# Moving the expert layer's tasks of each sequence to their own places on every engine, and its gate products of the third sequence to GpSimd

## The chip, the cores and the metric

The kernel runs on one core of one Trainium2 chip. The metric is the device time of one execution in microseconds (us); the time before is the median of three executions. One further execution was taken by the hardware profiler, and all rows of the trace come from it.

## The reference, cut to what matters

```python
def reference(x, ctx, ...):                      # x [4,256,256], ctx [4,256,128], all f32
    x = x + ssm(ctx, layernorm(x), ...)          # a Mamba block on ctx, gated by silu(layernorm(x))
    x = x + moe(layernorm(x), ...)
    return x

def ssm(hidden, z, ...):
    u = silu(causal_conv4(in_proj_w @ hidden) + conv_b)        # 256 channels x 256 steps, 4 sequences
    dt_lo, B, C = split(x_proj_w @ u)                          # 8, 16, 16 rows
    delta = softplus(dt_proj_w @ dt_lo + dt_proj_b)
    state = state * exp(delta * A[n]) + delta * u * B[n]       # a scan over time, for 16 states n
    y = sum_n state[n] * C[n] + D * u
    return (y * silu(z)).T

def moe(xf, ...):                                # 1024 tokens, 8 experts, top 2, D = 256, H = 128
    gates = softmax over the two largest of xf @ gate_w
    h = gelu(xf @ w1[e] + b1[e]);  out_e = h @ w2[e] + b2[e]
    return sum_e gates[:, e] * out_e + gelu(xf @ shared_w1 + shared_b1) @ shared_w2 + shared_b2
```

## The kernel before, in words

A group is one of the four sequences (G = 4, counted 0 to 3 in the code; "third group" is g = 2, "last group" g = 3). The scan works on units: 16 states of each group, so 64 units, each a tile of 128 partitions by 512 (two blocks of channels, 256 steps of time). The loop variable k on every engine is a step of two units, so that the scan takes k = 0 to 31, eight steps to a group. In a step VectorE forms two drives (L859), then two scans (L868); between and behind the scans lie the positions 0, 1 and 2 of the step, in which extra work may stand. GpSimd multiplies each scan's result by C (hc_product, L329), TensorE transposes and adds that product into a PSUM bank (sum_n, L1227), and ScalarE makes the decays (decay_exp, L665) ahead of the scan, as far as a function `ahead(k)` lets it. SyncE spreads the rows of B and C over the partitions, for each step. Rings couple the engines: 6 scan results, 5 products, 12 decays, 4 buffers each for B and C.

When the 16 units of a group are done, its tokens go through the expert layer, beside the scan of the next group. The tasks of a group, in the order of the data: finish_y (L886, y times silu(z)), residual (L908), norm (L915, L918) on VectorE; token_rstd (L438 to L443) on GpSimd; norm_scale (L613) on ScalarE; transpose_xf (L1247) on TensorE; xfT_out (L655), subtract_high (L1255), xfT_low (L649), a split of the tokens in two parts for exact products; logits and transpose_logits on TensorE with logits_out (L620) between them; top2 (L955 onward), pick, gate on VectorE with gate_shares (L459 to L467) on GpSimd; transpose_gates on TensorE and gatesT_out (L627) on ScalarE, which also writes the gate rows to HBM. spread_gates (L387) on SyncE brings them back as four tiles, spread over the partitions. The hidden layer comes in five pairs p = 0 to 4, of which pair 0 is the shared expert: up(g, p) is 12 matmuls (L1131 to L1133), gelu(g, p) two activations (L639), gating(g, p) for p = 1 to 4 one product of 128x512 by the gate tile, and down(g, p) is 8 matmuls (L1317). biases(g) is 4 matmuls (L1337), total(g) (L934) adds the result to x. For groups 0 and 1 gating stands on GpSimd (L486), for the third on VectorE (L926); `GP = 2` says so. The last group has no gating: its expert outputs are added with the gate as a scalar, by mix(e) on VectorE (L949), after down.

The last group has nothing to hide behind: what stands on the engines after the last scan (k = 31) is called the tail below. There VectorE finishes the last group's y in two halves (finish_tile, L896 to L902), and GpSimd does tile_rstd for each half.

What sets the order is a table written by hand for each engine: in step k = 8(g+1) + r, at position 0, 1 or 2, a task is issued. Engines run in order, and a task that waits for a semaphore holds all that is queued behind it. Steps of k over 31 have no scan, so they only give the order of what is left. Before, groups 0 and 1 share one table (`ffn`), and the third and the last have one each (`ffn_third`, `ffn_last`). The loop goes on for FFN steps after the scan; these cost nothing by themselves. Set-up tasks of groups 1 to 3 (convolve, project, dt_project, the silu and softplus passes) stand in a table `setup` in the first steps.

## Time and profile before

| | us |
|---|---|
| median of 3 executions | 186.48 (185.84 to 188.11) |
| the profiled execution's own time | 187.66 |
| its span in the trace | 185.7 |
| VectorE busy in the span | 157.7 (85%) |
| TensorE busy | 152.5 (82%) |
| ScalarE busy | 117.8 (63%) |
| GpSimd busy | 116.2 (63%) |

The span is what the rows below cover, from its first to its last instruction; 1.96 us of the execution lie around it. PE is TensorE, PEld its weight loads, DVE VectorE, ACT ScalarE, POOL GpSimd, SP SyncE; a q behind a name is the engine's instruction queue, where DMAs are issued.

### The profile page before, as it was taken

What the parts mean: (1) busy time and instruction counts of PE and PEld (TensorE: products, weight loads), DVE (VectorE), ACT (ScalarE), POOL (GpSimd) and SP (SyncE); (2) the same over time, 40 slices, a digit from 0 to 9 for tenths busy, and PEclk for the clock granted to TensorE, in tenths of its full rate; (3) what the DMA queues carried; (4) which work ended last, traced back from release to release, by engine and by line L of the source; (5) the groups of instructions that cost most, each with busy time, mean ns of one, the idle gap of its engine ahead of it and who ended that gap; (6) DMA issues with size and microseconds to landing.
All of it is one profiled execution on the core that took longest, in us unless ns stands there. A gap on an engine that the chain in (4) does not pass through costs nothing. (4 is left out here: it accounts for less than half of the span.)

```text
span 185.7 us, 3043 instructions
## 1 busy us (share of the span) xinstructions
PE 152.5 (82%) x939; PEld 129.7 (70%) x939; DVE 157.7 (85%) x281; ACT 117.8 (63%) x250; POOL 116.2 (63%) x137
## 2 busy tenths in 40 slices
PE   5999940979777359799987898549979979999993
PEld 4869940666446349698965698439868967898982
DVE  5866999999999999999999999999995988011565
ACT  3357999985599968947997552992285145524040
POOL 2030499988866298888979997379999823200400
PEclk9999997599955857999999999979999999999999
DMA  4993998324554307529540750796331035010001
GB/s 101 285 274 102 208 355 312 102 81 143 191 177 130 113 8 215 180 100 301 161 173 10 214 174 23 191 263 203 121 113 59 4 98 186 0 32 28 0 0 58
DMA packets 19474, 25.48 MB, mean 137 GB/s; under 512 B 2730, under 2 KB 9858, under 8 KB 19458
## 3 DMA queue, kind: packets, MB, share of 16 engines
q1 hardware_dynamic: 18868, 25.08, 43.6%
q10 hardware_dynamic: 590, 0.21, 0.5%
q8 instruction: 7, 0.11, 0.3%
q14 instruction: 9, 0.07, 0.1%
HBM read 24.08 MB, written 1.20 MB: 136 GB/s over the span
## 5 line engine op out<-in xcount | busy, mean ns | idle before, releaser
L329 POOL TENSOR_TENSOR hc<-hst,c_bc 128x512 f32<-128x512 f32 x63 | 80.5, 1304 | 16.0 <-DVE hst L868 15.6
L868 DVE TENSOR_TENSOR_SCAN hst<-decay,bank 128x512 f32<-128x512 f32 x64 | 75.1, 1205 | 0.0
L665 ACT ACTIVATE decay<-delta,aneg 128x255 f32<-128x255 f32 x128 | 52.0, 493 | 2.2 <-DVE delta L837 2.2
L1227 PE MATMUL bank<-ident,hc 128*128 128x128 f32 x256 | 39.9, 301 | 5.2 <-POOL hc L329 4.7
L1317 PE MATMUL bank<-w_dn,hid 128*128 128x256 f32 x160 | 39.0, 394 | 4.5 <-POOL hid L486 4.5
L859 DVE TENSOR_TENSOR bank<-bank,b_bc 128x512 f32<-128x512 f32 x64 | 40.9, 684 | 0.1
L1227 PEld LDWEIGHTS bank<-ident,hc 128*128 128x128 f32 x256 | 32.8, 155 | 10.1 <-POOL hc L329 7.1
L1317 PEld LDWEIGHTS bank<-w_dn,hid 128*128 128x128 f32 x160 | 30.4, 197 | 10.2 <-POOL hid L486 5.3
L639 ACT ACTIVATE hid<-bank,cols 128x256 f32<-128x256 f32 x40 | 16.6, 469 | 16.0 <-PE bank L1133 15.6
L1131 PE MATMUL bank<-xfT,w_ups 128*128 128x256 f32 x80 | 24.1, 302 | 0.0
L1133 PE MATMUL bank<-xfT,w_ups 128*128 128x256 f32 x80 | 22.6, 282 | 0.0
L1132 PE MATMUL bank<-xfT,w_ups 128*128 128x256 f32 x80 | 22.5, 281 | 0.0
L1131 PEld LDWEIGHTS bank<-xfT,w_ups 128*128 128x128 f32 x80 | 15.1, 188 | 0.3
L1132 PEld LDWEIGHTS bank<-xfT,w_ups 128*128 128x128 f32 x80 | 15.2, 190 | 0.1
L1133 PEld LDWEIGHTS bank<-xfT,w_ups 128*128 128x128 f32 x80 | 15.0, 187 | 0.0
L486 POOL TENSOR_TENSOR hid<-hid,w_up 128x512 f32<-128x512 f32 x8 | 10.0, 1272 | 4.3 <-DMA w_up<-gate_hbm 4.2
L613 ACT ACTIVATE ctx_nat<-x,nnmr,nrstd 128x256 f32<-128x256 f32 x8 | 4.5, 592 | 11.0 <-POOL nnmr L443 11.0
L1131 PE MATMUL bank<-ctxT,w_tapsT 128*128 128x256 f32 x32 | 10.0, 312 | 0.0
L1132 PE MATMUL bank<-ctxT,w_tapsT 128*128 128x256 f32 x32 | 9.6, 299 | 0.0
L1133 PE MATMUL bank<-ctxT,w_tapsT 128*128 128x256 f32 x32 | 9.5, 298 | 0.0
L1127 PE MATMUL bank<-ident,sz 128*128 128x128 f32 x16 | 3.0, 316 | 7.7 <-ACT sz L565 6.6
L934 DVE TENSOR_TENSOR x<-x,bank 128x512 f32<-128x512 f32 x4 | 2.7, 675 | 7.2 <-PE bank L1317 6.0
(134 smaller groups left out, 212.7 us busy)
## 6 DMA issues: line engine op xcount, KB each, us to landing
c_bc<-bc_hbm SPq DMA_DIRECT2D x32, 256.0 KB, 3.4
b_bc<-bc_hbm SPq DMA_DIRECT2D x31, 256.0 KB, 3.6
w_up<-gate_hbm SPq DMA_DIRECT2D x12, 256.0 KB, 3.8
x<-in_x_dram SPq DMA_DIRECT2D x2, 512.0 KB, 5.0
w_up<-in_L_ffn_w_dram SPq DMA_DIRECT2D x2, 512.0 KB, 5.2
w_dn<-in_L_ffn_w_dram SPq DMA_DIRECT2D x1, 1024.0 KB, 8.9
out_dram<-x SPq DMA_DIRECT2D x8, 128.0 KB, 2.2
ctx_nat<-in_ctx_dram SPq DMA_DIRECT2D x2, 128.0 KB, 2.5
```

The costliest lines, as they stand in the source:

```text
L329: return engine.tensor_tensor(chunked(hc[:, i % NP, :]), chunked(hst[:, i % NH, :]), both(c_bc[:, i // 2 % NC, i % 2, :]), ALU.mult)
L486: nc.gpsimd.tensor_tensor(hid32[:, p, :], hid32[:, p, :], gate_bc[:, p - 1], ALU.mult).then_inc(s_gatp, 1)
L613: nc.scalar.activation(xf[:, t, :], x[:, a, :], ACT.Identity, scale=nrstd[:, a:a + 1], bias=nnmr[:, a:a + 1]).then_inc(s_xf, 1)
L639: last = nc.scalar.activation(hid32[:, p, h * GW:(h + 1) * GW], up_out(g, p)[:, h * GW:(h + 1) * GW], ACT.Gelu, bias=b1T[:, j:j + 1])
L665: nc.scalar.activation(decay[:, i % NA, c, 1:L], delta[:, g, c, 1:L], ACT.Exp, scale=aneg[:, c, n:n + 1]).then_inc(s_decay, 1)
L859: nc.vector.tensor_tensor(chunked(p_dbu[i % 2][:]), chunked(p_du[:]), both(b_bc[:, i // 2 % NB, i % 2, :]), ALU.mult).then_inc(s_dbu, 1)
L868: nc.vector.tensor_tensor_scan(hst[:, i % NH], decay[:, i % NA].rearrange("p c l -> p (c l)"), p_dbu[i % 2][:], 0.0, ALU.mult, ALU.add).th ...
L1131: nc.tensor.matmul(o, left[0], right[0], start=start, stop=False, skip_group_check=shared)
L1132: nc.tensor.matmul(o, left[0], right[1], start=False, stop=False, skip_group_check=shared)
L1133: return nc.tensor.matmul(o, left[1], right[0], start=False, stop=stop, skip_group_check=shared)
L1227: last = nc.tensor.matmul(p_sum[:, t * D + c * P:t * D + (c + 1) * P], hc[:, i % NP, c * L + t * P:c * L + (t + 1) * P], ident[:], is_tran ...
L1317: last = nc.tensor.matmul(o, hid32[:, p, col:col + P], w_dn[:, j, :], start=(t == 0 and h == 0 and p == 0) or (own and (t == 0 or e == NE ...
```

## The change

Each group has a table of its own on every engine, and all places are new. GpSimd does gating for the third group too. Its core, engine by engine ("k" and "r" as above; a place is (r, position)):

```diff
-        GP = 2
+        ON_POOL = ((1, 2, 3, 4), (1, 2, 3, 4), (1, 2, 3, 4))
 def gated(g, p):
-            return (s_gatp, g * (PAIR - 1) + p) if g < GP else (s_gat, (g - GP) * (PAIR - 1) + p)
+            on_pool = p in ON_POOL[g]
+            count = sum((q in ON_POOL[h]) == on_pool for h in range(g + 1) for q in range(1, PAIR) if (h, q) <= (g, p))
+            return (s_gatp if on_pool else s_gat, count)
-        FFN = 59
+        FFN = 161
@@ SyncE
-                    if k == (g + 1) * STEPS + 10:
+                    if k == (g + 1) * STEPS + (9, 8, 9)[g]:
                         spread_gates(g)
@@ GpSimd
 ffn_first:   token_rstd r=1; gate_shares r=5 -> 4; gating 1,2,3 r=7, gating 4 r=10 (were 1,2 r=7; 3,4 r=9)
 ffn_second:  token_rstd r=1 -> 0; gate_shares 5 -> 3; gating 1,2,3,4 r=7 (were 1,2 r=7; 3,4 r=9)
 ffn_third:   token_rstd 1 -> 0; gate_shares 5 -> 4
+                if r == 9:
+                    gating(g, 1)
+                if r == 14:
+                    gating(g, 2)
+                if r == 26:
+                    gating(g, 3)
+                if r == 39:
+                    gating(g, 4)
 ffn_last:    tile_rstd(0) r=8 -> 22, tile_rstd(1) 9 -> 24, gate_shares 51 -> 65
 setup:       z_rstd(1), up_low(0), up_low(1) k=0; up_low(2) k=5; up_low(3) k=7
@@ ScalarE
 ffn_first:   norm_scale, xfT_out, xfT_low r=1; logits_out, gelu 0,1 r=2; gelu 2,3,4 r=3; gatesT_out r=4
 ffn_second:  norm_scale, xfT_out, xfT_low, logits_out r=2; gelu 0 r=3; gelu 1, gatesT_out r=4; gelu 2,3,4 r=6
 ffn_third:   norm_scale r=1 (was 0); xfT_out 2; xfT_low 3; logits_out, gelu 0,1,2, gatesT_out, gelu 3 r=4; gelu 4 r=6
 ffn_last:    norm_scale, xfT_out, table load, xfT_low, gelu 0, logits_out, gelu 1,2, gelu 3, gatesT_out, gelu 4
-                limit = DS * sum(k >= first for first in (0, 8, 12, 16))
+                limit = DS * sum(k >= first for first in (0, 8, 8, 16))
-                load, back = (3, 7) if k < (G - 1) * STEPS else (4, 7)
+                load, back = ((2, 7), (3, 7), (3, 6))[min(k // STEPS, G - 1) - 1]
 setup:       silus, rows_out(1), dt_rows(1), dt_rows(2) k=1 (silus was k=2); softplus(1), softplus(2) k=7 (were 4 and 8)
@@ VectorE
             def gating(g, p):
-                if g < GP:
-                    return
 (gating is no longer called: the four calls of ffn_third are gone)
 ffn_first:   finish_y (0,2), residual (1,1), norm (1,2), top2 (5,0), pick, gate (6,0), total (14,0)
 ffn_second:  finish_y (0,2), residual (1,0), norm (1,1), top2 (4,2), pick (5,0), gate (5,1), total (12,1)
              (both were: finish_y (1,0), residual (1,2), norm (2,2), top2 (6,0), pick (6,1), gate (6,2), total (15,1))
 ffn_third:   finish_y (0,2), residual, norm (1,0), top2 (5,0), pick (5,1), gate (5,2), total (31,2)
              (were: (1,1), (2,0), (2,2), (6,0), (6,1), (7,0), (19,0))
 ffn_last:    the same tasks in the same order, finish_tile(0), finish_tile(1), top2, pick, gate, mix ..., at new r
 setup:       up_high (0,1), (1,0), (3,1), (5,2) (were (0,2), (1,2) twice, (3,0)); softplus_end(2) (7,1) (was (12,0))
@@ TensorE
 ffn_third:   transpose_xf (1,2), subtract_high (3,0), up 0, logits (4,0), transpose_logits (5,0), up 1,2,3 (5,1),
              transpose_gates (5,2), down 0 (6,0), up 4, biases (7,0), down 1 (11,2), down 2 (30,1), down 3 (37,2),
              down 4 (47,1)
              (were: (2,2), (4,0), up 0 (4,2), logits (5,0), (5,1), up 1 (6,1), up 2 (6,2), up 3, transpose_gates (7,0),
              up 4, down 0, biases (8,2), down 1 (9,1), down 2 (10,0), down 3 (13,0), down 4 (19,1))
 ffn_last:    transpose_xf, subtract_high (38,1), logits (39,2), up 0, up 1, down 0, transpose_logits, down 1, up 2, up 3,
              down 2, transpose_gates, up 4, biases, down 3, down 4
 ffn_first, ffn_second: all but down 4 of the first group one to three steps earlier, or in the same step
 setup:       project(1) (0,0), project(2) (1,1), dt_project(1) (2,0), transpose_sz (2,1), (2,2) twice, (6,1)
```

In steps of k this puts the third group's (7,0) into step 31, ahead of the last four sums (sum_n of units 60 to 63), where up 4 and biases now are; its (8,2) of before is in step 32, behind them. In the tail TensorE's order is now: down 1, down 2, down 3 of the third group, transpose_xf and subtract_high of the last, down 4 of the third, logits of the last, and then as listed. GpSimd's is gating 1, 2, 3, tile_rstd(0), tile_rstd(1), gating 4, gate_shares.

## Rows read from the trace of the kernel before

**Rows 1.** The page: the chain that ended last, by line.
```profile
PE bank L1317 10%; PE bank L1133 2%; PE bank L1131 2%; PE bank L1132 2%; PE bank L1337 1%; DVE hst L868 1%; DVE hc L329 0%; PE bank L1227 0%; DVEq L66 0%; PE bank L1247 0%; PE bank L1127 0%; PE bank L1255 0%; DVE x L949 0%
```

**Rows 2.** Stretches: length, busy of PE, PEld, DVE, ACT, POOL; PEclk, DMA, GB/s.
```profile
116.00:151.00 35.00, 28.39 (x185) 24.77 (x183) 32.63 (x54) 20.67 (x46) 28.47 (x29) 0.95 0.43 127
151.00:186.00 35.00, 31.24 (x179) 26.66 (x179) 15.21 (x43) 10.46 (x20) 5.21 (x13) 1.00 0.16 53
```

**Rows 3.** Timeline, VectorE, end of the scan: start, us, what, idle before.
```profile
135.83 1.27 DVE L859 TENSOR_TENSOR bank<-bank,b_bc 128x512 f32<-128x512 f32 x2
...
139.25 1.27 DVE L859 TENSOR_TENSOR bank<-bank,b_bc 128x512 f32<-128x512 f32 x2
142.66 0.17 DVE L955 COPY lg<-bank 128x16 f32<-128x16 f32 x1 [2.14 <-PE bank L1127]
...
150.52 0.69 DVE L329 TENSOR_TENSOR hc<-hst,c_bc 128x512 f32<-128x512 f32 x1
151.96 0.43 DVE L896 TENSOR_TENSOR bank<-bank,sz 128x256 f32<-128x256 f32 x1 [0.75 <-PE bank L1227]
```

**Rows 4.** The chain that ended last, in order of time: start, us, what.
```profile
151.27 0.65 PE bank L1227 x4
151.92 0.13 PE bank L1131
...
153.37 1.73 PE bank L1317 x8
155.10 1.06 PE bank L1337 x4
...
182.53 0.14 DVE x L949
```

**Rows 5.** Groups of instructions by line: busy us, mean ns, idle before.
```profile
L486 POOL TENSOR_TENSOR hid<-hid,w_up 128x512 f32<-128x512 f32 x8 | 10.0, 1272 | 4.3 <-DMA w_up<-gate_hbm 4.2
...
L926 DVE TENSOR_TENSOR hid<-hid,w_up 128x512 f32<-128x512 f32 x4 | 2.7, 688 | 0.5 <-DMA w_up<-gate_hbm 0.5
```

**Rows 6.** Timeline, GpSimd: second group's gating, third's and last's rstd.
```profile
121.99 2.50 POOL L486 TENSOR_TENSOR hid<-hid,w_up 128x512 f32<-128x512 f32 x2 [4.24 <-DMA w_up<-gate_hbm]
...
131.94 0.22 POOL L438 TENSOR_SCALAR nrstd<-nmv 128x2 f32<-128x2 f32 x1
...
148.80 1.27 POOL L329 TENSOR_TENSOR hc<-hst,c_bc 128x512 f32<-128x512 f32 x1 [0.69 <-DVE hst L868]
153.62 0.67 POOL L438 TENSOR_SCALAR nrstd<-nmv 128x1 f32<-128x1 f32 x1 [3.54 <-DVE nmv L902]
...
155.20 0.21 POOL L443 TENSOR_TENSOR nnmr<-nnmr,nrstd 128x1 f32<-128x1 f32 x1
```

**Rows 7.** Timeline, the third group's gate rows: ScalarE, SyncE, VectorE.
```profile
148.65 0.36 ACT L627 COPY gatesT<-bank 9x256 f32<-9x256 f32 x1 [2.68 <-PE bank L1127]
...
150.36 1.75 SPq L387 DMA_DIRECT2D w_up<-gate_hbm  x4
...
154.67 1.37 DVE L926 TENSOR_TENSOR hid<-hid,w_up 128x512 f32<-128x512 f32 x2 [0.47 <-DMA w_up<-gate_hbm]
```

**Rows 8.** Timeline, the last group's norm: ScalarE.
```profile
155.56 0.60 ACT L613 ACTIVATE ctx_nat<-x,nnmr,nrstd 128x256 f32<-128x256 f32 x1
...
161.24 0.59 ACT L655 CAST xfT<-bank 128x512 fp32r<-128x512 f32 x1
```

**Rows 9.** Timeline, VectorE, the first group: its norm and a later drive.
```profile
63.89 0.30 DVE L918 BATCH_NORM_AGGREGATE nmv<-nstat 128x2 f32<-128x6 f32 x2
...
71.55 1.28 DVE L859 TENSOR_TENSOR bank<-bank,b_bc 128x512 f32<-128x512 f32 x2
```

**Rows 10.** Timeline, TensorE, the first group: transpose_xf and transpose_logits.
```profile
67.21 1.09 PE L1247 MATMUL bank<-ident,ctx_nat 128*128 128x128 f32 x4 [5.14 <-ACT ctx_nat L613]
...
75.67 0.29 PE L1127 MATMUL bank<-ident,lgT 8*128 8x8 f32 x2 [1.16 <-ACT lgT L620]
```

**Rows 11.** The stretch around that transpose_xf; columns as in rows 2.
```profile
66.00:68.00 2.00, 0.79 (x4) 0.68 (x5) 2.00 (x3) 1.56 (x3) 2.00 (x2) 0.50 0.00 0
```

More of the change, by code:

```diff
@@ L533, in _ @@
                 setup(k)
-                for g in range(G - 2):
-                    ffn(g, k - (g + 1) * STEPS)
+                ffn_first(k - STEPS)
+                ffn_second(k - 2 * STEPS)
                 ffn_third(k - (G - 1) * STEPS)
@@ L666, in decay_exp, with ffn_first, ffn_second @@
                                          scale=aneg[:, c, n:n + 1]).then_inc(s_decay, 1)
-            def ffn(g, r):
+            def ffn_first(r):
+                g = 0
+                if r == 1:
+                    norm_scale(g)
+                    xfT_out(g)
+                    xfT_low(g)
+                if r == 2:
+                    logits_out(g)
+                    nc.scalar.preload_act_table_set("gelu_and_others")
+                    gelu(g, 0)
+                    gelu(g, 1)
+                if r == 3:
+                    gelu(g, 2)
+                    gelu(g, 3)
+                    gelu(g, 4)
+                if r == 4:
+                    gatesT_out(g)
+                if r == 7:
+                    nc.scalar.preload_act_table_set("natural_log_exp_and_others")
+            def ffn_second(r):
+                g = 1
                 if r == 2:
@@ L779, in _ @@
                 setup(k)
-                for g in range(G - 2):
-                    ffn(g, k - (g + 1) * STEPS)
+                ffn_first(k - STEPS)
+                ffn_second(k - 2 * STEPS)
                 ffn_third(k - (G - 1) * STEPS)
@@ L1031, in setup, with ffn_first, ffn_second @@
                     drive_factor(3)
-            def ffn(g, r, at):
+            def ffn_first(r, at):
+                g = 0
+                if (r, at) == (0, 2):
+                    finish_y(g)
+                if (r, at) == (1, 1):
+                    residual(g)
+                if (r, at) == (1, 2):
+                    norm(g)
+                if (r, at) == (5, 0):
+                    top2(g)
+                if (r, at) == (6, 0):
+                    pick(g)
+                    gate(g)
+                if (r, at) == (14, 0):
+                    total(g)
+            def ffn_second(r, at):
+                g = 1
+                if (r, at) == (0, 2):
+                    finish_y(g)
                 if (r, at) == (1, 0):
-                    finish_y(g)
-                if (r, at) == (1, 2):
                     residual(g)
-                if (r, at) == (2, 2):
+                if (r, at) == (1, 1):
                     norm(g)
-                if (r, at) == (6, 0):
+                if (r, at) == (4, 2):
                     top2(g)
-                if (r, at) == (6, 1):
+                if (r, at) == (5, 0):
                     pick(g)
-                if (r, at) == (6, 2):
+                if (r, at) == (5, 1):
                     gate(g)
-                if (r, at) == (15, 1):
+                if (r, at) == (12, 1):
                     total(g)
@@ L1102, in extras @@
                 setup(k, at)
-                for g in range(G - 2):
-                    ffn(g, k - (g + 1) * STEPS, at)
+                ffn_first(k - STEPS, at)
+                ffn_second(k - 2 * STEPS, at)
                 ffn_third(k - (G - 1) * STEPS, at)
@@ L1367, in ffn @@
                     down(g, 2)
-                if (r, at) == (10, 2):
-                    biases(g)
+                if (r, at) == (9, 1):
                     down(g, 3)
@@ L1459, in extras @@
                 setup(k, at)
-                for g in range(G - 2):
-                    ffn(g, k - (g + 1) * STEPS, at)
+                ffn_first(k - STEPS, at)
+                ffn_second(k - 2 * STEPS, at)
                 ffn_third(k - (G - 1) * STEPS, at)
```

333 lines of the change are left out of this document (181 added, 152 removed).

## The prediction

> **What bounds the kernel now.** I read the chain first. It is TensorE almost alone: matmuls of down, up and biases [rows 1]. In order of time it begins with the sum of the last unit at 151.27, and from there TensorE's pieces touch each other down to VectorE's last mix at 182.53 [rows 4]. So the tail is 30.6 us of TensorE work without a hole, from 151.92, where the last sum ends, to 182.53. The stretches say the same: from 151 to 186 TensorE is busy 31.2 of 35 us, VectorE 15.2, GpSimd 5.2 [rows 2]. What starts that tail is the scan, and the scan is VectorE's: from 116 to 151 it is busy 32.6 of 35 us. In the timeline a step without extras takes 139.25 - 135.83 = 3.42 us, back to back, and its one hole is 2.14 us at 142.66, where the third group's top2 waits for transpose_logits [rows 3]. While VectorE is full, TensorE is not: 28.4 busy of 35, at a mean clock of 0.95 [rows 2]. Two things can therefore shorten the kernel: an earlier end of the scan, and TensorE work taken out of the tail into the 6.6 us that it has free before.
>
> **The third group's top2 comes unheld.** VectorE's work in the scan is the same before and after: no task is added, and all that moved stays inside it. Only its holes count. top2 waited because the group's norm was late. GpSimd began token_rstd at 131.94 [rows 6], though VectorE was through before, since the multiplying for the second group stood ahead of it, itself begun only at 121.99 after 4.24 us of waiting for gate rows [rows 6]. SyncE now issues those rows at k = 24 and no longer at 26, behind the stores of step 25, and the second group's gates are made about 1.3 steps, 4.5 us, earlier. So that wait should be gone, and the rows must come through within 4 us of slack. I put the four multiplies at 4 x 1.27 = 5.1 us from the end of unit 47's product (117.7), the next two products at 2.5, and token_rstd at 125.3 to 126.9. norm_scale, transpose_xf and the split then go through some 6 us before they did. top2 moves one step (3.4 us) earlier; I find transpose_logits done near 135.5 and top2 due near 138.1. Removed: 2.14 us. Bounds: 0, if another link of that chain takes it back, to 2.14, which is all that VectorE idles there.
>
> **TensorE work leaves the tail.** Up 4, down 0 and biases of the third group stood behind the last sum: 12 matmuls from 151.92 to 153.37 (1.45 us), 8 matmuls 1.73, 4 matmuls 1.06 [rows 4]. They now stand in steps 30 and 31. Together 4.24 us. What hides them is the 6.6 us free before. Adding up from the second group's down 1 at 119.1 all that is left (downs 7, sums of 16 units 7, five ups 7.2, down 0, biases, the small ones 3) I get 27.4 us, to end at 146.5 against 149.2, when the last product is ready; with the waits I walked through, it just fits, within 0.1 us. If it doesn't, the last sums slip; between 0 and 2.6 us of the 4.24 would come back. I take 0.1.
>
> **What is late next in the tail.** Call E the end of the last sum. Before, TensorE had 4.24 us more to do while VectorE, GpSimd and ScalarE prepared the last group's tokens; that cover is gone, and gating is added to GpSimd's queue. By rows: the last product on GpSimd (148.80, 1.27) ended 1.85 us ahead of E [rows 6]. Three multiplies of 1.27 [rows 5] end at E + 1.95. Behind them in the queue stand tile_rstd(0) and (1), each 155.41 - 153.62 = 1.8 us [rows 6]: E + 3.75 and E + 5.55; VectorE's halves are ready at E + 1.65 and E + 3.2, so only GpSimd's queue counts. norm_scale 0.60 [rows 8] gives E + 6.15. TensorE runs down 1, 2, 3 (3 x 1.73) until E + 5.2 and is idle for 1.0. Then the transposes (0.3), and xfT_out 0.59 [rows 8] with its semaphores, which nothing covers: idle 0.7. The table load before xfT_low is hidden by down 4. New idle 1.8 us in all. Bounds: 0, if the halves overlap better than I have it, and 3.9, if nothing of rstd and xfT is covered (the two rstds and the load that I hid, less what down 3 and down 4 still cover). I take 1.8, the walk by rows. From the last group's logits on, the order of tasks leaves each a matmul block to hide it, and TensorE is as dense as before: 18.4 us to the end. VectorE's four multiplies (0.69 each [rows 5]) were hidden before; taking them away gives nothing by itself.
>
> A rule of the Trainium skill speaks against this move: "GPSIMD Engine Reference", section "Engine selection", gives elementwise products on a tile to VectorE and calls GpSimd about twice as slow with two inputs. The rows agree on the ratio, 1272 against 688 ns, 1.85 [rows 5]. If the engine's own speed decided here, the sum would be worse by 2.3 us; the rival below works that out from rows.
>
> **The gate rows of the third group.** They were copied at 148.65, issued by SyncE at 150.36, and VectorE's second multiply still waited for its tile until 154.67 [rows 7]: 6.0 us from copy to second tile. Now gate stands at the end of step 29, near 142, and the copy at 142.4, so that the tiles lie there at about 148 to 148.5; the first multiply could begin at 148.6 at the earliest. Nothing is charged. If they come later, all of GpSimd's queue slips, the rstds too.
>
> **The first group's top2 is pulled forward.** It goes from step 14 to 13, and its norm ahead by half a step. Before, from the end of the norm (64.2) to the end of transpose_logits (75.96) it took 11.8 us [rows 9, 10]. Now VectorE's norm ends near 61.5 and the drives of step 13, behind which top2 stands, end near 72.8 (the drives at 71.55 plus 1.27 [rows 9]): 11.3 us. TensorE ran at half speed there: granted clock 0.50, 1.2 GHz, from 66 to 68, after 5.14 us of idle [rows 10, 11]. Now up 0 comes ahead of logits and up 1 ahead of transpose_logits; at half clock both double (1.45 more each). Against that, two table loads and a softplus have left ScalarE's part of the chain. Bounds of the stall: 0 and 1.8; I take 0.5.
>
> **Set-up.** silus moves from k = 2 to 1, projections and softplus forward. VectorE had no hole there. The nearest margin I find is unit 8's decay, ready near 35.6 against a scan at 36.8, since silus (8.9 us with its two table loads) now stands ahead of decays 8 to 11. Charged 0, bound 1 us.
>
> **Sum.** 2.14 + 4.24 - 0.1 - 1.8 - 0.5 = 4.0 us. The span goes from 185.7 to 181.7, the profiled execution from 187.66 to 183.7. It lay 1.18 above the median, so for the median I take 186.48 - 4.0 = 182.5.
>
> **The rivals.**
> - *Dense tail.* The rstds hide and no stall comes: 2.14 + 4.24 = 6.4, giving 180.1. For it: the rows before show no hole in the tail. Against it: GpSimd's queue as worked out.
> - *The pulled tasks stall.* top2 of the first group waits its 1.8 and the packed TensorE passes 1 us of its work on to the tail: 4.0 - 1.3 - 0.9 = 1.8, giving 184.7. For it: half clock in just this stretch. If only GpSimd's speed decides (4 x (1272 - 688) ns = 2.3 us on the path, because TensorE waits for each product), it ends near the same, 184.8. Against that: three downs take 5.2 us, three multiplies 3.8.
> - *The gate rows come late, and GpSimd's queue passes it on (slower).* The place is gating 1 in the tail. If the tile comes as it did before, at about E + 1.6 for the first, three multiplies end at E + 5.6, the rstds at E + 9.2, transposes and split at E + 11.3, where down 4 still stands ahead of logits; E + 13 and 18.4 more is 31.4 against 30.6 before: 0.8 us slower, 187.3, with no gain at the end of the scan. It decides from the moment at which the last product leaves GpSimd, E - 1.85: a first tile later than that costs each us once, and some 3 us of delay with the hole of 2.14 us back make it slower than before. For it: a queue held by its first waiter, as for 4.24 us at 121.99. Against it: gate is 5 us earlier.
> - *The change doesn't do what it says.* VectorE never gated inside the scan, so "VectorE gates nothing" frees nothing on the path; what counts is the new places. If these moved nothing either, the time would be 186.5.
>
> **How the numbers follow.** Forecast 0.53; dense tail 0.12; stalls 0.22; late rows 0.06; nothing 0.07. The range, from the dense tail to below the late rows: 180.3 to 186.0; the forecast's own is 181.2 to 183.9. A measurement of this kernel can tell about 2% from no change. Faster by over 2% means under 182.75: half of the forecast and all of the dense tail, rounded up, 0.48. Slower by over 2% (190.2) needs late rows and a stall in the scan together: 0.03. Within: 0.49.
>
> **What would show it.** Right: no hole of VectorE at the third group's top2; the last scan about 2 us earlier; TensorE's up 4, down 0 and biases of the third group ahead of the last sum; two holes of 1.0 and 0.7 us around the last group's transposes, the first put down to ScalarE's norm behind GpSimd. Wrong: a new hole of VectorE ahead of top2 in the first group over 1 us, GpSimd waiting for gate rows in the tail, the last sum late by TensorE's backlog, or half clock in the tail.

## The result, and the profile after

Taken beside 18 executions of the kernel before (median 188.56 us), 18 executions of the kernel after have a median of 185.56 us. Their ratio is 0.9862, with a 95% interval of 0.9823 to 0.9902: 1.4%, or 2.6 us, faster. (Ratios, here and below, compare only the executions within 1.5% of the fastest of their kernel, so this one isn't the quotient of the two medians, 0.984.) The forecast was 4.0 us less than the 186.48 of the first three executions; 185.56 is 0.9 below that figure, which turned out to be low for this kernel. The profiled execution took 186.47 us with a span of 184.3 us, 1.4 less than before's. One pair of profiles doesn't carry the last microsecond: when the scan begins differs from execution to execution, with the arrival of the inputs (VectorE's first product of delta and u starts at 17.74 before, at 18.20 after, and between 15.90 and 19.13 in the experiments). So I count in two pieces: the scan, from that first product to VectorE's last product (L329 before, L331 after), and the tail, from the last product to the end of the span.

| | scan | tail |
|---|---|---|
| before | 150.52 - 17.74 = 132.78 | 185.7 - 150.52 = 35.18 |
| after | 151.57 - 18.20 = 133.37 | 184.3 - 151.57 = 32.73 |

The tail is 2.45 us shorter, where the sum had 4.24 - 1.8 = 2.44. The scan is 0.59 longer, where the sum had it 1.5 shorter. The page of the kernel after (parts 1, 2 and 4: busy time, the clock by slices, the chain) has busy time much as before, and quite another chain:

```profile
PE 156.8 (85%) x939; PEld 131.2 (71%) x939; DVE 154.6 (84%) x277; ACT 115.6 (63%) x248; POOL 120.9 (66%) x141
...
PEclk9999999855995556999999999999999999999999
...
PE 36%; ACT 27%; issue 12%; DVE 12%; POOL 9%; DMA 1%; ACTq 1%; DVEq 1%; SPq 0%; POOLq 0%
ACT decay L684 16%; DVE hst L903 7%; PE bank L1267 6%; PE bank L1357 6%; PE bank L1171 5%; PE bank L1173 5%; PE bank L1172 5%; POOL hc L331 4%; PE bank L1167 4%; POOL hid L487 2%; PE bank L1240 2%; DVE bank L894 2%; ACT sz L584 2%; PE bank L1287 1%; DMA ctx_nat<-in_ctx_dram 1%
```

Before, the chain was the tail's matmuls [rows 1]. After, it goes on back through the holes of the scan, through the first group's logits and ScalarE's decays. The slices of PEclk say when: the digits 5 and 6 stand at about 37 to 46 and 55 to 74 us.

VectorE's timeline after (start, us, line, idle before) shows where the scan lost its gain:

```profile
48.91 0.69 DVE L872 SCALAR_TENSOR_TENSOR delta<-bank,sp 128x512 f32<-128x512 f32 x1 [0.38 <-ACT sp L624]
...
50.65 1.46 DVE L882 TENSOR_TENSOR bank<-delta,u 128x512 f32<-128x512 f32 x1
...
75.11 0.18 DVE L988 COPY lg<-bank 128x16 f32<-128x16 f32 x1 [2.52 <-PE bank L1167]
...
139.75 1.27 DVE L894 TENSOR_TENSOR bank<-bank,b_bc 128x512 f32<-128x512 f32 x2
140.93 0.16 DVE L988 COPY lg<-bank 128x16 f32<-128x16 f32 x1
...
151.57 0.69 DVE L331 TENSOR_TENSOR hc<-hst,c_bc 128x512 f32<-128x512 f32 x1
153.01 0.43 DVE L931 TENSOR_TENSOR bank<-bank,sz 128x256 f32<-128x256 f32 x1 [0.75 <-PE bank L1267]
```

The hole of 2.14 us at the third group's top2 [rows 3] is gone: at 140.93 the copy follows the drives with nothing between. A hole of 2.52 us stands in its place at the first group's top2, 66 us earlier. The stretch from first to last product as one row (length, busy of PE, PEld, DVE, ACT, POOL, clock, DMA), first of the kernel before:

```profile
17.74:150.52 132.78, 105.75 (x680) 90.35 (x678) 130.07 (x197) 98.53 (x216) 107.98 (x106) 0.90 0.49 153
```

and then of the kernel after:

```profile
18.20:151.57 133.37, 113.10 (x699) 94.40 (x698) 129.36 (x197) 98.83 (x217) 107.91 (x106) 0.90 0.52 160
```

VectorE is 0.7 us less busy and 1.3 us more idle (2.7 before, 4.0 after). TensorE has 7.4 us more busy time there; 4.2 of it is the work moved in; the other 3.2 I can't split by rows.

The tail after, on TensorE, from the last sums to the last group's split:

```profile
151.77 1.20 PE L1267 MATMUL bank<-ident,hc 128*128 128x128 f32 x8 [0.51 <-POOL hc L331]
153.44 5.45 PE L1357 MATMUL bank<-w_dn,hid 128*128 128x256 f32 x24 [0.47 <-POOL hid L487]
158.73 0.38 PE L1287 MATMUL bank<-ident,ctx_nat 128*128 128x128 f32 x2
159.39 0.44 PE L1287 MATMUL bank<-ident,ctx_nat 128*128 128x128 f32 x2 [0.28 <-ACT ctx_nat L632]
160.50 0.50 PE L1295 MATMUL bank<-xfT,minus_ident 128*128 128x512 f32 x1 [0.68 <-ACT xfT L674]
```

Up 4, down 0 and biases of the third group no longer stand there [rows 4]; the three downs come first, and after them the two holes that were forecast. GpSimd's timeline of the same stretch shows what makes the holes of 0.47 and 0.28:

```profile
150.45 1.27 POOL L331 TENSOR_TENSOR hc<-hst,c_bc 128x512 f32<-128x512 f32 x1 [0.90 <-DVE hst L903]
151.68 4.18 POOL L487 TENSOR_TENSOR hid<-hid,w_up 128x512 f32<-128x512 f32 x3
155.94 0.23 POOL L440 TENSOR_SCALAR nrstd<-nmv 128x1 f32<-128x1 f32 x1
...
158.51 0.19 POOL L445 TENSOR_TENSOR nnmr<-nnmr,nrstd 128x1 f32<-128x1 f32 x1
158.65 1.27 POOL L487 TENSOR_TENSOR hid<-hid,w_up 128x512 f32<-128x512 f32 x1
```

GpSimd waits for no gate rows [rows 7]; its three multiplies take 4.18, not 3 x 1.27 [rows 5].

### The profile page after: what moved, and what is told of

Read it like the earlier page. It is cut to its first block, busy times and chain, and to the rows that moved or that the text cites. A ratio compares the mean times of both kernels' runs of the same rounds, so it can differ in the third digit from the quotient of the medians.

```text
span 184.3 us, 3041 instructions
## 1 busy us (share of the span) xinstructions
PE 156.8 (85%) x939; PEld 131.2 (71%) x939; DVE 154.6 (84%) x277; ACT 115.6 (63%) x248; POOL 120.9 (66%) x141
## 4 chain that ended last, share of the span: by engine, by line
PE 36%; ACT 27%; issue 12%; DVE 12%; POOL 9%; DMA 1%; ACTq 1%; DVEq 1%; SPq 0%; POOLq 0%
ACT decay L684 16%; DVE hst L903 7%; PE bank L1267 6%; PE bank L1357 6%; PE bank L1171 5%; PE bank L1173 5%; PE bank L1172 5%; POOL hc L331 4%; PE bank L1167 4%; POOL hid L487 2%; PE bank L1240 2%; DVE bank L894 2%; ACT sz L584 2%; PE bank L1287 1%; DMA ctx_nat<-in_ctx_dram 1%
## 5 line engine op out<-in xcount | busy, mean ns | idle before, releaser
L331 POOL TENSOR_TENSOR hc<-hst,c_bc 128x512 f32<-128x512 f32 x63 | 80.7, 1303 | 20.8 <-DVE hst L903 15.3
L1267 PE MATMUL bank<-ident,hc 128*128 128x128 f32 x256 | 41.9, 303 | 7.7 <-POOL hc L331 7.7
L1357 PE MATMUL bank<-w_dn,hid 128*128 128x256 f32 x160 | 37.6, 384 | 2.5 <-POOL hid L487 1.6
L1357 PEld LDWEIGHTS bank<-w_dn,hid 128*128 128x128 f32 x160 | 29.4, 190 | 7.6 <-POOL hid L487 2.3
L1171 PE MATMUL bank<-xfT,w_ups 128*128 128x256 f32 x80 | 24.3, 304 | 0.0
L1173 PE MATMUL bank<-xfT,w_ups 128*128 128x256 f32 x80 | 23.1, 289 | 0.0
L1172 PE MATMUL bank<-xfT,w_ups 128*128 128x256 f32 x80 | 23.0, 288 | 0.0
L1171 PEld LDWEIGHTS bank<-xfT,w_ups 128*128 128x128 f32 x80 | 15.7, 196 | 0.3 <-ACT xfT L668 0.2
L1172 PEld LDWEIGHTS bank<-xfT,w_ups 128*128 128x128 f32 x80 | 15.7, 197 | 0.0
L1173 PEld LDWEIGHTS bank<-xfT,w_ups 128*128 128x128 f32 x80 | 15.6, 194 | 0.0
L487 POOL TENSOR_TENSOR hid<-hid,w_up 128x512 f32<-128x512 f32 x12 | 15.5, 1311 | 0.0
L1240 PE MATMUL bank<-xdt,dtT 9*128 9x256 f32 x16 | 6.1, 514 | 5.1 <-ACT xdt L604 5.1
L1171 PE MATMUL bank<-ctxT,w_tapsT 128*128 128x256 f32 x32 | 10.2, 320 | 0.0
L1172 PE MATMUL bank<-ctxT,w_tapsT 128*128 128x256 f32 x32 | 9.8, 307 | 0.0
L1173 PE MATMUL bank<-ctxT,w_tapsT 128*128 128x256 f32 x32 | 9.8, 306 | 0.0
```

Source lines behind the costliest of these rows:

```text
L331: return engine.tensor_tensor(chunked(hc[:, i % NP, :]), chunked(hst[:, i % NH, :]), both(c_bc[:, i // 2 % NC, i % 2, :]), ALU.mult)
L487: nc.gpsimd.tensor_tensor(hid32[:, p, :], hid32[:, p, :], gate_bc[:, p - 1], ALU.mult).then_inc(s_gatp, 1)
L1171: nc.tensor.matmul(o, left[0], right[0], start=start, stop=False, skip_group_check=shared)
L1172: nc.tensor.matmul(o, left[0], right[1], start=False, stop=False, skip_group_check=shared)
L1173: return nc.tensor.matmul(o, left[1], right[0], start=False, stop=stop, skip_group_check=shared)
L1240: last = nc.tensor.matmul(dt_out(g)[:, c * L:(c + 1) * L], dtT[BC:XR + 1, c, :], xdt[BC:XR + 1, g, :], start=True, stop=True)
```

## The experiments

All ratios are to the kernel before, run on the same chip beside each.

**1. The first group's top2 at its old step.**

```diff
 VectorE, ffn_first (kernel after)
-                if (r, at) == (5, 0):
-                    top2(g)
                 if (r, at) == (6, 0):
-                    pick(g)
-                    gate(g)
+                    top2(g)
+                if (r, at) == (6, 1):
+                    pick(g)
+                if (r, at) == (6, 2):
+                    gate(g)
 GpSimd: gate_shares r == 4 -> 5.   TensorE: transpose_gates (6, 1) -> (6, 2)
```

> The kernel after, with the first group's top2, pick and gate on VectorE one step later (the places of before), and gate_shares and transpose_gates moved with them. Theory A: the first group's top2 was pulled ahead of what TensorE can deliver, and the hole of 2.52 us costs the scan its full length; here the hole is gone, the last scan ends some 2.3 to 2.8 us earlier and the kernel takes about 2.5 us less than after (ratio to before near 0.97). Rival B: VectorE has slack later and takes the hole back; then the time stays within 0.5 us of after's.

Measured: 181.57 us, ratio 0.9664 (0.957 to 0.976). The hole is gone. The scan takes 147.24 - 16.39 = 130.85 us, 2.5 less than after's. That this equals the hole is chance: VectorE was also 1.1 us less busy (128.25 against 129.36), and a new hole has come, as VectorE's timeline of this kernel shows:

```profile
30.73 1.30 DVE L894 TENSOR_TENSOR bank<-bank,b_bc 128x512 f32<-128x512 f32 x2 [2.00 <-DMA b_bc<-bc_hbm]
```

This execution began its scan 1.8 us sooner than after's and waited at 30.7 for rows of B. The same wait, 1.6 us, stands in both other experiments of this batch that started at 15.9, and in none that started at 17.6 or later, so an early start seems to be mostly given back. Rival B, a time within 0.5 us of after's, falls. Theory A holds; that the hole cost the scan its length is seen best where the scan began as late as after's: 131.13 us with the hole down to 0.31 (experiment 7), 130.67 without it (experiment 9), against after's 133.37.

**2. Logits ahead of the ups, top2 where after has it.**

```diff
 TensorE, ffn_first (kernel after)
                 if (r, at) == (3, 1):
-                    up(g, 0)
                     logits(g)
+                    up(g, 0)
                 if (r, at) == (4, 0):
+                    transpose_logits(g)
                     up(g, 1)
-                if (r, at) == (4, 1):
-                    transpose_logits(g)
```

> The kernel after, with TensorE's order in the first group changed alone: logits ahead of up 0, transpose_logits ahead of up 1. top2 stays where after has it. Theory A1: the two ups ahead of it, at half clock 2.9 and at changing clock 1.5 us, are what makes transpose_logits late; the hole of 2.52 us at top2 shrinks to under 0.3 us and the kernel gains about 2.3 us on after. Rival B1: ScalarE is what is late (norm_scale, a softplus and decays ahead of logits_out, which ends at 72.6 in after); then transpose_logits can't come before about 73.2 and the hole stays at 0.5 to 1 us; the gain is 1.5 us.

Measured: 184.45 us, ratio 0.9794 (0.970 to 0.989); its five executions lie between 181.93 and 187.33, so the time alone doesn't settle it. VectorE's timeline of this kernel does:

```profile
70.59 0.17 DVE L988 COPY lg<-bank 128x16 f32<-128x16 f32 x1 [0.33 <-PE bank L1167]
```

The hole shrank from 2.52 to 0.33 us by TensorE's order alone, at half clock here too (0.50 from 54 to 70). ScalarE, which rival B1 named, could have kept 0.5 to 1 us of it, and didn't. The gain on after that theory A1 gave, 2.3 us, isn't shown: the ratios differ by 0.7%, and their intervals overlap.

**3. Only the third and last group's tables.**

```diff
 kernel before
-        GP = 2
+        GP = 3
 ffn_third, ffn_last on the four engines: those of after
 ScalarE: load, back of the last eight steps (4, 7) -> (3, 6)
 SyncE: spread_gates at (10, 10, 10)[g] -> (10, 10, 9)[g];  FFN = 59 -> 161
```

> The kernel before, with only the third and the last group's tables of after on all four engines (with GpSimd gating for the third group, its gate rows and its decays' limits); set-up and the first two groups as before. Theory A: the tail's gain of about 2.5 us comes from up 4, down 0 and biases moved ahead of the last sum, and is independent of the rest; the kernel takes 2.4 us less than before from the tail, and up to 2.1 more if top2's hole goes, 183 to 184.5 us beside a before of 186.5 to 188.5 (ratio 0.975 to 0.987). Rival: the third group's early norm needs the second group's earlier gating; then top2's hole grows from 2.14 to 4 us or more, since top2 stands one step earlier, and half or all of the tail's gain is lost (ratio 0.99 to 1.0).

Measured: 194.16 us, ratio 1.030 (1.021 to 1.039). Slower than either expectation. top2's hole grew to 5.07 us, as the rival had it. But the larger part was named by neither. TensorE's timeline of this kernel has it:

```profile
152.53 3.75 PE L1319 MATMUL bank<-w_dn,hid 128*128 128x256 f32 x8 [4.66 <-DVE x L944]
```

That is down 0 of the third group, in step 30, waiting for the bank that total of the second group (L944) frees; total stood in step 31. The last sums are queued behind it, and VectorE's last product waits for them, as its own timeline shows:

```profile
157.14 0.69 DVE L329 TENSOR_TENSOR hc<-hst,c_bc 128x512 f32<-128x512 f32 x1 [3.63 <-PE bank L1229]
161.87 0.43 DVE L906 TENSOR_TENSOR bank<-bank,sz 128x256 f32<-128x256 f32 x1 [4.04 <-PE bank L1229]
```

So the new place of the second group's total (step 28) is a condition of the gain in the tail; experiment 12, with total there, has the tail of after. My prediction didn't name it.

**4. The third group's multiplies on VectorE again.**

```diff
 kernel after
-        ON_POOL = (..., ..., (1, 2, 3, 4))
+        ON_POOL = (..., ..., ())
 VectorE, ffn_third: gating 1 at (9, 0), 2 at (11, 0), 3 at (25, 0), 4 at (26, 0); GpSimd's four calls gone
```

> The kernel after, with the third group's four multiplies on VectorE again, between its halves of finish_tile in the tail. Theory A: who multiplies is worth little, since the three downs cover the multiplies; the holes before the first down (0.47 us) and at the last group's norm (0.28 us) shrink, the rest of the tail stays, and the time is within 0.7 us of after's (0 to 0.7 less). Rival from the ratio of the two engines, 1.27 against 0.69 us for one: the multiplies are on the path, and the kernel gains 2.3 us on after.

Measured: 185.65 us, ratio 0.9878 (0.980 to 0.995), beside after's 0.9862. The tail takes 181.9 - 149.10 = 32.8 us, against 32.73. The two holes shrank as expected, from 0.75 to 0.31 us in all, but from the last sum to the last group's logits TensorE still took 9.4 us, as in after. Who multiplies makes no difference that shows; the 2.3 us of the engines' ratio are not on the path.

**5. Only the casts' places.**

```diff
 kernel before, VectorE: up_high 0 to 3 at (0,2), (1,2), (1,2), (3,0) -> (0,1), (1,0), (3,1), (5,2)
 GpSimd: up_low(2) k = 2 -> 5, up_low(3) k = 5 -> 7
```

> The kernel before, with only the four casts up_high and the two last up_low in the places of after. Theory C: VectorE's cast and GpSimd's two-input work hold each other up; at the new places the casts take 0.5 to 0.8 us and not 1.2 to 1.5, so VectorE's four casts shrink from 4.5 to about 2.4 us and the kernel gains about 2 us on before (ratio 0.989). Rival: the difference between the two profiles comes from something else in the change; then the casts take as long as before. A second rival: the casts shrink, but a wait for the rows of B takes the place of what they leave, and the time stays within 0.5 us of before.

Measured: 187.39 us, ratio 0.9919 (0.989 to 0.995). Its trace has the four casts at 0.47, 0.62, 0.97 and 0.67 us, 2.7 in all against 4.5 before (and 2.3 in after). VectorE's timeline, first two rows of the kernel before:

```profile
22.21 0.70 DVE L1007 CAST w_ups<-w_up 128x640 fp32r<-128x640 f32 x1
...
26.27 2.38 DVE L1007 CAST w_ups<-w_up 128x640 fp32r<-128x640 f32 x2
```

then of this kernel, a cast and the wait that took its place:

```profile
21.98 0.47 DVE L1007 CAST w_ups<-w_up 128x640 fp32r<-128x640 f32 x1
...
49.79 0.69 DVE L837 SCALAR_TENSOR_TENSOR delta<-bank,sp 128x512 f32<-128x512 f32 x1 [1.34 <-ACT sp L605]
```

Theory C holds for the casts. The second rival named the wrong wait: no wait for the rows of B came, but others took up what the casts left. The scan takes 151.77 - 18.62 = 133.15 us in this profile, no less than before, with new waits of 1.34 us at softplus_end and 0.43 at the first top2, and 2.42 instead of 2.14 at the third. The ratio credits the kernel with 1.5 us all the same; that profiled execution, 189.34 us, was the slowest of its twelve.

**6. Experiment 1, and the loads of w_dn three steps later.**

```diff
 kernel of experiment 1, SyncE
-                if k == 2:
+                if k == 5:
                     load(w_dn[:, 0:NE, :], ...)
```

> The first experiment's kernel (the first group's top2 one step later), and SyncE issues the loads of w_dn and b2 at k = 5 and no longer at k = 2. Theory D: the hole of 2.0 us at 30.7, where VectorE waits for the rows of B, stands there because 1.25 MB of w_dn are issued just ahead of them; here it is gone, and the span from VectorE's first product to its last falls from 130.85 to about 128.9 us; the kernel gains up to 2 us on the first experiment (ratio to before 0.957). Rival: the rows are late for want of bandwidth of all loads; then at least 1.5 us of the hole stay.

Measured: 183.7 us, ratio 0.9707 (0.963 to 0.979), no better than experiment 1. The profiled execution, 186.95 us, was the slowest of its four. The wait for B's rows is absent, but this execution also started late (19.13), when no kernel has that wait, so theory D is left open. Another hole, of 2.67 us, stood ahead of scan 16, and ScalarE's timeline of this kernel shows the way to it, ScalarE waiting for TensorE:

```profile
52.79 0.59 ACT L599 COPY sz<-bank 128x512 f32<-128x512 f32 x1 [2.54 <-PE bank L1168]
54.84 0.36 ACT L610 COPY bc_rows<-bank 32x256 f32<-32x256 f32 x1 [1.46 <-PE bank L1231]
...
56.02 4.09 ACT L684 ACTIVATE decay<-delta,aneg 128x255 f32<-128x255 f32 x10
```

TensorE ran its sums at half speed there (16 in 3.68 us, against 16 in 1.97 in experiment 1's trace at the same place).

**7. Filler matmuls ahead of the first group's transposes.**

```diff
 kernel after, TensorE, ffn_first
+                if (r, at) in ((1, 0), (2, 0)):
+                    pe.wait_ge(s_delta, 1)
+                    for _ in range(12):
+                        nc.tensor.matmul(bank[2][:, 0:L], w_tapsT[:, 0, 0, 0, :], ctxT[:, 0, 0, 0:L], start=True, stop=True)
```

> The kernel after, with 24 matmuls on TensorE that write into a PSUM bank that nobody reads before it is overwritten (12 in each of steps 9 and 10, ahead of the first group's transpose_xf). Nothing is left out. Theory A1: top2's hole of 2.52 us is there because TensorE runs at half clock from 56 to 72.6 us; kept busy with these, the clock is back at full speed before up 0, the two ups and logits take 3.6 us and not 5.8, and the hole shrinks to under 0.5 us. Rival: TensorE's extra work (2.9 to 5.8 us) delays the sums and the transposes instead, and the hole stays or grows; or the clock doesn't rise, and the hole grows to over 4 us.

Measured: 184.72 us, ratio 0.9795 (0.975 to 0.984), so 0.7% less than after with 24 matmuls more, though the two intervals still touch. The scan of the profile is surer: 149.61 - 18.48 = 131.13 us, 2.24 less than after's, and VectorE's hole, in its timeline, is 0.31 us, 2.21 less:

```profile
73.17 0.17 DVE L988 COPY lg<-bank 128x16 f32<-128x16 f32 x1 [0.31 <-PE bank L1167]
```

Stretches of 2 us around it (columns as in rows 2), first of the kernel after:

```profile
62.00:64.00 2.00, 2.00 (x7) 1.48 (x6) 2.00 (x3) 1.80 (x5) 1.57 (x4) 0.50 0.46 153
...
68.00:70.00 2.00, 2.00 (x10) 2.00 (x10) 2.00 (x3) 2.00 (x5) 1.46 (x2) 0.50 0.57 191
70.00:72.00 2.00, 2.00 (x11) 1.50 (x10) 2.00 (x4) 1.28 (x3) 1.63 (x2) 0.50 0.66 167
```

then with the fillers:

```profile
62.00:64.00 2.00, 1.67 (x8) 1.04 (x8) 2.00 (x4) 1.90 (x5) 1.52 (x5) 1.00 0.41 97
...
68.00:70.00 2.00, 2.00 (x12) 1.84 (x12) 2.00 (x4) 1.94 (x5) 1.75 (x2) 0.55 0.56 201
70.00:72.00 2.00, 2.00 (x20) 1.91 (x18) 2.00 (x3) 1.66 (x3) 1.36 (x2) 1.00 0.50 107
```

The clock column reads 0.50, 1.2 GHz, in after from 56 to 72; with the fillers it reads 1.00, 2.4 GHz, to 66, falls for some 4 us in spite of them, and is back at 70. So half clock is one condition of the hole, and TensorE's order (experiment 2) is another; with either one gone, some 0.3 us are left. My number for how the clock would go was too good: the first up still ran slow. The Trainium skill, "TensorE: Matmul & The Clock Gate", Part 1, has the clock throttled by default and released by activity. The two runs agree as far as the added work came with the higher clock; but in after TensorE was busy for 1.41 to 2.00 of each 2 us from 56 to 72, and the clock stayed at 0.50 all the same.

**8. The second group's gate rows earlier.**

```diff
 kernel before, SyncE
-                    if k == (g + 1) * STEPS + 10:
+                    if k == (g + 1) * STEPS + (10, 8, 10)[g]:
```

> The kernel before, with one change: SyncE issues the second group's gate rows at k = 24 and no longer at 26, ahead of the stores of step 25. Theory E: the hole of 2.14 us at the third group's top2 is the end of a chain that begins with GpSimd's wait of 4.24 us for these rows; here that wait is under 1 us, token_rstd of the third group starts 3 us earlier, the hole is gone and the last scan ends 2.1 us earlier (ratio 0.989). Rival: another link holds top2 (the split, or the queue of ScalarE); then GpSimd's wait goes and 1 us or more of the hole stays.

Measured: 188.49 us, ratio 0.9924 (0.987 to 0.998). GpSimd's wait of 4.24 us [rows 6] is gone, and so is the hole at 142, in VectorE's timeline of this kernel:

```profile
141.08 1.27 DVE L859 TENSOR_TENSOR bank<-bank,b_bc 128x512 f32<-128x512 f32 x2
142.26 0.16 DVE L955 COPY lg<-bank 128x16 f32<-128x16 f32 x1
```

But the scan is only 0.3 us shorter (150.11 - 17.63 = 132.48), since a new wait stands in it, for rows of B; the same timeline some 20 us earlier:

```profile
121.91 1.30 DVE L859 TENSOR_TENSOR bank<-bank,b_bc 128x512 f32<-128x512 f32 x2 [1.88 <-DMA b_bc<-bc_hbm]
```

That wait makes VectorE reach top2 1.9 us later, and this alone would nearly have covered the hole. The third group's token_rstd began at 131.00 and not 131.94, 0.9 us earlier where theory E had 3, now waiting 1.16 us for VectorE's norm. So theory E is borne out in that GpSimd's queue no longer holds token_rstd, but this run doesn't show by itself that the hole is gone for that reason. SyncE's issue of the four gate tiles now stands ahead of rows of B, which may be what makes them late; in after the tiles also stand ahead of such rows, and the wait isn't there.

**9, 10 and 11. Fillers in set-up too; the loads moved; pair 1 on VectorE.** All start from experiment 1. Number 9 adds to experiment 7's fillers 30 more ahead of dt_project(1); 10 adds the loads of experiment 6; 11 adds to that:

```diff
-        ON_POOL = (..., ..., (1, 2, 3, 4))
+        ON_POOL = (..., ..., (2, 3, 4))
 VectorE, ffn_third: gating 1 at (9, 0)
```

> The first experiment's kernel (the first group's top2 at its old step) with filler matmuls on TensorE: 30 ahead of dt_project(1), where TensorE is idle for 4.6 us, and 12 each in steps 9 and 10. Nothing is left out. Theory F: the spread between executions of one kernel, some 2 us, comes largely from whether TensorE is back at full clock at 38 us or only at 45 to 56; with the fillers it keeps full clock from 31 us on, VectorE's span from its first product to its last stays at 130.8 us or falls by up to 0.5, and the runs lie closer together (within 1.5 us), with a median at or below 181.5 us. Rival: the fillers delay the sums, GpSimd and VectorE wait for them, and the median rises by 1 us or more.

Measured: 182.39 us, ratio 0.9681 (0.963 to 0.973), against 0.9664 without them. The mean clock rose to 0.963, but the scan was 130.67 us, no shorter: its seven executions still lie 3.0 us apart. Two of them with nearly the same mean clock, 0.963 and 0.960, are 2.1 us apart. The scan is within theory F's bounds, but for the spread the theory falls: that isn't the clock's alone.

> The same with the loads of w_dn and b2 at k = 5. In the run with these loads moved alone, the wait for B's rows was gone, but a hole of 2.67 us stood ahead of scan 16, since ScalarE waited for a TensorE at half clock (transposes of sz, project(3)). Theory F: with fillers that hole is gone too, VectorE's span from first product to last is about 128.9 us, and the kernel takes 1 to 2 us less than the same with the loads at k = 2. Rival: the loads at k = 5 collide with the rows of B and C of the next steps; then a new wait of 1 us or more stands between 33 and 50 us.

Measured: 184.01 us, ratio 0.9773 (0.972 to 0.983), while the scan of its profile took 148.98 - 18.31 = 130.67 us, the same as number 9's. Neither the 128.9 of the theory nor the new wait of the rival. The median is 1.6 us above number 9's, with intervals that touch, as it was 2.1 higher with the loads moved in experiment 6 (183.7 against 181.57); the profiles don't show why. They do show one cost. In both, the product of delta and u took 1.8 us and a decay was late behind it; VectorE's timeline of number 10:

```profile
50.28 1.82 DVE L882 TENSOR_TENSOR bank<-delta,u 128x512 f32<-128x512 f32 x1
...
53.92 2.33 DVE L903 TENSOR_TENSOR_SCAN hst<-decay,bank 128x512 f32<-128x512 f32 x2 [0.48 <-DVE bank L894]
```

> The same as the one with moved loads and fillers, and VectorE multiplies pair 1 of the third group, between its last product and finish_tile(0), where it is idle for 0.75 us; GpSimd keeps pairs 2, 3 and 4. Theory: the hole of 0.47 us ahead of the first down goes, GpSimd's queue ahead of tile_rstd is one multiply of 1.3 us shorter, so the hole at the last group's norm (0.28 us) goes too; from the last product to the end 32.7 us become 31.9. Rival: the gate tile isn't there that early and VectorE's multiply delays finish_tile; then the tail stays or gets longer.

Measured: 183.61 us, ratio 0.975 (0.969 to 0.981), the same as number 10. The tail was 181.7 - 148.93 = 32.8 us, not 31.9. The rival has the result, but by another cause than it named: VectorE's multiply, beside two on GpSimd, took 1.75 us and made the first down wait 1.02, in the timeline of all engines of number 11:

```profile
149.40 3.02 POOL L487 TENSOR_TENSOR hid<-hid,w_up 128x512 f32<-128x512 f32 x2 [0.33 <-DMA w_up<-gate_hbm]
149.54 1.75 DVE L957 TENSOR_TENSOR hid<-hid,w_up 128x512 f32<-128x512 f32 x1
...
151.35 5.45 PE L1358 MATMUL bank<-w_dn,hid 128*128 128x256 f32 x24 [1.02 <-DVE hid L957]
```

**12. All tables but the first group's and set-up's.**

```diff
 kernel of experiment 3
+ ffn_second on the four engines: that of after, for g = 1; ffn only for g = 0
- SyncE: spread_gates at (10, 10, 9)[g]
+ SyncE: spread_gates at (10, 8, 9)[g]
```

> The kernel before with the tables of after for the second, third and last group on all four engines, and SyncE's gate rows for them; set-up and the first group stay as before. In the run with the third and last tables alone, the third group's down 0 waited 4.66 us for the second group's total, which stood in step 31; here total stands in step 28, as in after. Theory G: everything that after gains comes from these three tables, and everything that it loses from the first group's table; so there is no hole of over 0.5 us at any top2, VectorE's span from first to last product falls from 132.8 to 130.6 or less, from the last product to the end it takes 32.7 us and not 35.2, and the ratio to before is 0.970 to 0.978, better than after's 0.986. Rival: the first group's earlier table is needed for the second group's; then a hole of over 1 us stands at the second group's top2 or ahead of a scan in its steps.

Measured: 190.66 us, ratio 1.013 (1.007 to 1.019). The rival holds. The tail is 188.3 - 155.59 = 32.7 us, the third group's hole is absent, and the scan without its one hole is 137.11 - 6.32 = 130.8, near the 130.6 expected. But that hole is 6.32 us, at the second group's top2. The timelines of this kernel, of ScalarE and TensorE ahead of that hole, and then of VectorE at it:

```profile
89.75 8.85 ACT L684 ACTIVATE decay<-delta,aneg 128x255 f32<-128x255 f32 x22
98.50 1.08 ACT L632 ACTIVATE ctx_nat<-x,nnmr,nrstd 128x256 f32<-128x256 f32 x2
```

```profile
99.23 1.09 PE L1295 MATMUL bank<-ident,ctx_nat 128*128 128x128 f32 x4 [6.26 <-ACT ctx_nat L632]
...
104.73 3.72 PE L1365 MATMUL bank<-w_dn,hid 128*128 128x256 f32 x16
```

```profile
110.85 0.17 DVE L995 COPY lg<-bank 128x16 f32<-128x16 f32 x1 [6.32 <-PE bank L1175]
```

The first group's biases and downs 3 and 4 lie ahead of the second group's logits on TensorE, in the same step 18; TensorE had first been idle for 6.26 us, waiting for norm_scale, which began at 98.50 behind a run of decays on ScalarE, though token_rstd had been through at 94.7. No run takes the two links apart. The tables are one system: a group's early places need the group before to be out of the way.

## Why the prediction was right and wrong

**Right: the third group's top2.** Removed, 2.14 of 2.14 us: transpose_logits was done at 138.71, 2.2 us before VectorE came to top2. Experiment 8 makes it likely, and doesn't show, that GpSimd's wait for gate rows had made it late. The walk ran some 3 us early all along: token_rstd began at 128.40 and not 125.3, top2 at 140.93 and not 138.1, and the gates were copied at 145.18 and not 142.4. Of that, 2.5 us is what VectorE had lost at the first group's top2.

**Right in its total, by luck in part: the tail.** Up 4, down 0 and biases moved out, 4.24 us; new holes on TensorE are 1.43 against the 1.8 forecast; and from the end of the last sum (152.97) to VectorE's end it took 2.4 us less, as summed. But 4.24 - 1.43 is 2.8, and the missing 0.4 I can't assign, so the agreement is partly luck. There were 0.47 us ahead of the first down that I had not seen: GpSimd's last product ended 1.3 us ahead of the last sum's end and not 1.85, since total no longer stands between VectorE's last two scans as it did before, and the three multiplies, the first of them beside VectorE's last product, took 4.18 and not 3.8. At the last group's norm it was 0.28 and not 1.0: the three multiplies ended 0.9 us later than I had them, but the two tile_rstd took 1.3 us each and not 1.8, and the downs had begun later too. The split took 0.68 against 0.7. TensorE's backlog cost nothing: the last sum ended 0.71 us after the last product, before and after. Experiments 4 and 11 show that the engine of the multiplies doesn't matter here. The Trainium skill's rule that I had weighed against this move ("GPSIMD Engine Reference", section "Engine selection", GpSimd about twice as slow with two inputs) has its ratio right here, 1.85 [rows 5], but that ratio is off the path.

**Wrong: the first group's top2.** The step that failed is "bounds of the stall: 0 and 1.8; I take 0.5". It measured 2.52 us, outside my bounds. The room was as I had it: from the norm (61.14) to the end of the drives (72.59) 11.45 us, 11.3 forecast. What had to fit in wasn't: from the end of the norm to transpose_logits it took 75.08 - 61.14 = 13.9 us, against 11.8 before [rows 9, 10]. TensorE's timeline after has the first matmuls of up 0, of logits and of up 1:

```profile
67.99 0.58 PE L1171 MATMUL bank<-xfT,w_ups 128*128 128x256 f32 x1
...
70.72 0.41 PE L1171 MATMUL bank<-xfT,gws 128*8 128x256 f32 x1
...
72.71 0.39 PE L1171 MATMUL bank<-xfT,w_ups 128*128 128x256 f32 x1
```

and ScalarE's has logits_out:

```profile
72.24 0.36 ACT L639 COPY lgT<-bank 8x256 f32<-8x256 f32 x1 [0.89 <-PE bank L1173]
```

Up 0 and logits ran at half clock, 2.73 and 1.28 us; up 1, at full clock again, took 1.5. Before, one up stood between logits and transpose_logits, and it ran (72.83 to 74.5) while ScalarE was still busy ahead of logits_out (75.27); now there are two, the first of them ahead of logits. My sum charged what half clock adds to each, 1.45 us (up 1 never paid it), but not the second up itself. Against that it set two table loads and a softplus gone from ScalarE, without a price; and ScalarE wasn't what was late: it stood idle for 0.89 us until logits came, so what had left it bought nothing there. Experiments 1, 2 and 7 remove the hole by three roads (later top2, other order, faster clock), which shows the mechanism: a place too early for what TensorE had to do first, at half clock.

**Wrong: set-up charged at nothing.** Two costs and one gain lay in it. VectorE's four casts fell from 4.5 to 2.3 us. Its products of delta and u grew from 2.7 to 3.7 us, 1.46 for the second one, and 0.4 us of wait came at softplus_end. That is 0.8 us gained, for no reason that I had given. With the 0.38 us by which the new hole at top2 exceeds the old one, the scan should be 0.4 shorter, and it is 0.59 longer. Of the 1.0 between, 0.4 are two short waits of VectorE (0.17 at 36.1, 0.22 at 80.2), and 0.6 I can't assign.

So the scan came out 2.1 us worse than summed (+0.59 and not -1.5). The stall at top2 is 2.0 of that; what set-up gained and what I can't assign cancel. The rival "the pulled tasks stall", 184.7, had the right place. A version that puts only that task back, with pick, gate and what hangs on them, experiment 1, beats both kernels: 0.9664 to before, so some 2% faster than after, with the intervals 0.957 to 0.976 and 0.982 to 0.990 apart.

One slip in the prediction's chances: half of the forecast's 0.53 and all of the dense tail's 0.12 are 0.39, and not 0.48.

Left open: why two executions of one kernel differ by 2 to 3 us (the start of the scan and the clock account for part), whether the loads of w_dn cause the wait for B's rows after an early start, and whether moving them costs time.

## What to carry to other kernels

When a table of tasks is moved ahead as a whole, check each task against the engine that feeds it at the clock that engine has in that stretch, not at its best; the one task that is a step too early costs the bound engine its full hole, and here ate the whole gain of another. Work that is taken out of a tail without cover is worth its matmul time less the chain that it was hiding, and that difference can be estimated from rows; here the total came within 0.1 us, while single terms missed by up to 0.7. A part of such a schedule tried alone can be slower than either whole (experiments 3 and 12), so such a test says which conditions the gain has, and not what the part is worth.

## What the runs showed of the hardware

VectorE's operations with two SBUF inputs, and its cast, can stretch beside GpSimd's products: delta times u took 0.67 us at best and 1.46 to 1.82 beside them, the gate product 0.69 and 1.75, the cast of 128x640 0.47 at best and 1.2 to 1.45 beside them, while drives (0.68) and scans (1.2), with one input in PSUM, kept their time. The Trainium skill, "GPSIMD Engine Reference", section "Key points", names this contention for two SBUF inputs and two-port modes. The rows agree for two SBUF inputs; the cast has one, and in which mode it ran no row shows. That the loser can be either engine, I had not expected. In after, delta times u began at 50.65 behind a product of GpSimd that was under way, and took 1.46; at 86.74 it began 0.16 us ahead of GpSimd's product, and kept 0.68, while that product took 1.64 and not 1.27.
